# Layer 0 attention of a gated two-layer decoder: four groups in one fixed order, with own tiles and banks, and later splits

**Profile.** The page is one execution under the profiler, slowest core; times in us unless marked ns, Lnnn a source line. Parts: engine busy times, 40 slices in busy tenths (PEclk is TensorE's granted clock), DMA queues, the critical chain, the costliest instruction groups (busy, mean ns, idle before and its releaser), DMA issues.

```text
span 750.1 us, 18152 instructions
## 1 busy us (share of the span) xinstructions
PE 667.0 (89%) x6219; PEld 524.0 (70%) x6219; DVE 597.3 (80%) x1804; ACT 538.4 (72%) x1912; POOL 178.6 (24%) x205
## 2 busy tenths in 40 slices
PE   1767698969888889999999999999999999999977
PEld 1646477857776657776777867778677787777856
DVE  1766766433885999999999999999999999999774
ACT  2536222623457789888898888988988898888846
POOL 1121257000003212224131231313314132141311
PEclk9978899965999999999999999999999999999999
DMA  7700000600000000000000000000000000000000
GB/s 205 300 0 0 0 1 5 221 0 0 1 1 1 2 1 2 5 0 3 3 0 3 0 3 3 0 3 0 3 3 0 3 0 3 3 0 3 3 4 8
DMA packets 13585, 15.06 MB, mean 20 GB/s; under 512 B 2130, under 2 KB 10731, under 8 KB 13300
## 3 DMA queue, kind: packets, MB, share of 16 engines
q1 hardware_dynamic: 11024, 13.74, 5.3%
q10 hardware_dynamic: 2532, 0.95, 0.5%
HBM read 13.64 MB, written 1.05 MB: 20 GB/s over the span
## 4 chain that ended last, share of the span: by engine, by line
PE 73%; issue 12%; DVE 5%; ACT 4%; POOL 2%; ACTq 1%; DMA 1%; POOLq 0%; DVEq 0%
PE bank L1685 7%; PE bank L1653 7%; PE bank L1642 5%; PE bank L1516 5%; PE bank L1569 4%; PE bank L1518 4%; PE bank L1517 4%; PE bank L1671 4%; PE bank L1583 4%; PE bank L1435 4%; PE bank L1590 4%; PE bank L1576 3%; PE bank L1451 3%; PE bank L1552 2%; PE bank L1444 2%
## 5 line engine op out<-in xcount | busy, mean ns | idle before, releaser
L467 POOL TENSOR_TENSOR merge_region<-merge_region,late_region 128x512 f32<-128x512 f32 x64 | 71.7, 1120 | 106.3 <-DVE late_region L1137 106.3
L662 ACT ACTIVATE merge_region<-bank,late_region 128x128 f32<-128x128 f32 x256 | 89.8, 391 | 0.1
L711 ACT ACTIVATE early_region<-bank,late_region 128x64 f32<-128x64 f32 x256 | 76.5, 336 | 0.1
L483 POOL TENSOR_TENSOR early_region<-early_region,late_region 128x512 f32<-128x512 f32 x32 | 34.4, 1076 | 148.7 <-DVE late_region L1246 148.7
L1685 PEld LDWEIGHTS bank<-expert_region,early_region 128*128 128x128 f32 x512 | 62.9, 192 | 4.7 <-ACT early_region L729 0.9
L1685 PE MATMUL bank<-expert_region,early_region 128*128 128x128 f32 x512 | 64.0, 275 | 0.4 <-ACT early_region L729 0.4
L1653 PE MATMUL bank<-expert_region,w1n 128*128 128x512 f32 x128 | 63.8, 603 | 0.0
L662 ACT ACTIVATION_READ_ACCUMULATOR merge_region<-bank,late_region 128x1 f32 x256 | 59.3, 232 | 0.0
L711 ACT ACTIVATION_READ_ACCUMULATOR early_region<-bank,late_region 128x1 f32 x256 | 58.8, 230 | 0.0
L1576 PEld LDWEIGHTS bank<-ident,merge_region 128*128 128x128 f32 x256 | 31.6, 141 | 28.8 <-issue 23.9
L1132 DVE TENSOR_REDUCE late_region<-bank 128x4 f32<-128x512 f32 x64 | 43.6, 681 | 6.4 <-PE bank L1569 5.3
(11 more groups left out here) (312 smaller groups left out, 1939.2 us busy)
## 6 DMA issues: line engine op xcount, KB each, us to landing
expert_region<-in_L_ffn_TW SPq DMA_DIRECT2D x2, 2048.0 KB, 9.8
x_all<-in_x SPq DMA_DIRECT2D x4, 256.0 KB, 6.5
early_region<-in_ctx SPq DMA_DIRECT2D x4, 256.0 KB, 7.7
expert_region<-in_L_ffn_w_out SPq DMA_DIRECT2D x1, 1024.0 KB, 12.9
out_x<-w1n SPq DMA_DIRECT2D x16, 64.0 KB, 1.5
wq<-in_L_xattn_Wq SPq DMA_DIRECT2D x1, 512.0 KB
wk<-in_L_xattn_Wk SPq DMA_DIRECT2D x1, 512.0 KB
value_region<-in_L_xattn_Wv SPq DMA_DIRECT2D x1, 512.0 KB
```

Source lines behind the costliest of these rows:

```text
L467: nc.gpsimd.tensor_tensor(part, part, rinv[:, 4 * j:4 * j + 4].unsqueeze(2).to_broadcast([P, 4, S]), ALU.mult).then_inc(t["x_pn"].sem, 1)
L662: ins = nc.scalar.activation(Pm[:, 4 * j + h, :], bank[S_BANK[j]][:, h * S:(h + 1) * S], ACT.Exp, bias=nmx[:, 4 * j + h:4 * j + h + 1], ac ...
L711: ins = nc.scalar.activation(P2[:, g, at], bank[T_BANK[g]][:, at], ACT.Exp, bias=nm2[:, g, h:h + 1], accum_out=den[:, g, h:h + 1])
```

**Timings so far.**

- measured times: 752.52, 752.72, 754.52 us; median 752.72 us
- the profiled execution: 751.92 us, span 750.1 us
- busy PE, DVE, ACT, POOL in the span: 667.0, 597.3, 538.4, 178.6 us
- mean granted TensorE clock: 0.949
- layer 0 attention with its loads: from the start to about 95 us
- mix stage: about 95 to 129 us
- feed-forward stage of layer 0: about 129 to 195 us
- layer 1: from about 195 us

**Computes.**

```python
def _L0_xattn_ref(encoder_hc, decoder_hq, w_sim, b_sim, W_qv, b_qv):
    d = encoder_hc.shape[-1]
    w1, w2, w3 = (w_sim[:d], w_sim[d:2 * d], w_sim[2 * d:])
    Sim = (encoder_hc @ w1)[:, :, None] + (decoder_hq @ w2)[:, None, :] + jnp.einsum('bid,bjd->bij', encoder_hc * w3, decoder_hq) + b_sim[0]
    A = jax.nn.softmax(Sim, axis=2)
    hq_hat = jnp.einsum('bij,bjd->bid', A, decoder_hq)
    Batt = jax.nn.softmax(jnp.max(Sim, axis=2), axis=1)
    hc_bar = jnp.einsum('bi,bid->bd', Batt, encoder_hc)[:, None, :]
    hc_hat = jnp.broadcast_to(hc_bar, encoder_hc.shape)
    feats = jnp.concatenate([encoder_hc, hq_hat, encoder_hc * hq_hat, encoder_hc * hc_hat], axis=-1)
    return feats @ W_qv + b_qv
...
def _L0_ffn_ref(hidden_states, gate_w1, gate_b1, gate_w2, gate_b2, W1, b1, W2, b2, TW1, Tb1, TW2, Tb2):
    x = hidden_states
    h = jax.nn.relu(jnp.einsum('bsh,oh->bso', x, gate_w1) + gate_b1)
    g = (jnp.einsum('bso,eo->bse', h, gate_w2) + gate_b2).mean(axis=1)
    mW1 = W1 + jnp.einsum('be,efh->bfh', g, TW1)
    mW2 = W2 + jnp.einsum('be,ehf->bhf', g, TW2)
    ...
    u = jax.nn.gelu(jnp.einsum('bsh,bfh->bsf', x, mW1) + mb1[:, None, :])
    return jnp.einsum('bsf,bhf->bsh', u, mW2) + mb2[:, None, :]
...
x = x + jnp.tanh(g_xattn[0]) * _L0_xattn_ref(_layernorm(x, axis=-1), ctx_1024, ...)
x = x + jnp.tanh(g_ffn[0]) * _L0_ffn_ref(_layernorm(x, axis=-1), ...)
x = x + jnp.tanh(g_xattn[1]) * _L1_xattn_ref(_layernorm(x, axis=-1), ctx_1024, ...)
x = x + jnp.tanh(g_ffn[1]) * _L1_ffn_ref(_layernorm(x, axis=-1), ...)
```

**Change tried.**

- All four groups are in flight at once, each with its own tiles and two PSUM banks. There is no loop any more: each engine has one fixed order of the stages of the four groups.
- Work of a group: centring is no longer an operation of its own (the mean goes into the square as its bias and into one scale operation); the context is read in place and not copied; the first and the fourth feature share one product, with a weight made for each batch, so that a batch takes three matmuls for its projection and not four; the spread maximum is a transpose and not a matmul; the bias is added to x ahead of time on POOL. POOL also takes the softmax scaling and the third feature from DVE, and ACT the copy of the turned weights.
- Loads: x and context by pairs of groups, each with its own signal; the feed-forward weights of layer 0 are loaded by SP behind them and turned only near the end of the attention.
- The maxima of the projection weights move from the end of the attention into the mix stage, the scales worked out from them to the start of the feed-forward stage, and `upper` of block n comes after batch n + 2 and not after batch n.
- In layer 1's first steps half of the weight preparation moves some stages later.

```diff
-        flows = [Flow() for _ in range(2)]
+        flows = [Flow() for _ in range(B // GB)]
...
-            w.bank = bank[4 * i:4 * i + 4]
+            w.bank = bank[2 * i:2 * i + 2]
...
+            def row_weights(g):
+                w = flows[g]
+                pool.wait_ge(a["a_rA"].sem, g + 1)
+                nc.gpsimd.tensor_tensor(w.A, w.A, w.rA.unsqueeze(2).to_broadcast([P, GB, S]), ALU.mult)\
+                    .then_inc(a["a_A"].sem, 1)
...
-            with act.Fori(0, B // GB // 2) as i:
-                for stage in (squared_in, transposed, exp_rows, exp_batch, attended, squared_out, normed, gate_hidden):
-                    stage(2 * i, flows[0]), stage(2 * i + 1, flows[1])
+            squared_in(0), squared_in(1), squared_in(2), squared_in(3), context_turned(0), turned_in(0)
+            context_turned(1), turned_in(1), context_turned(2), turned_in(2), context_turned(3), turned_in(3)
+            exp_rows(0), exp_rows(1), exp_rows(2), exp_rows(3), weights_turned(0), exp_batch(0), exp_batch(1)
+            weights_turned(1), weights_turned(2), weights_turned(3), attended(0), attended(1), attended(2)
...
-            act.wait_ge(scales_up.sem, 1)
             for b in range(B):
                 gelu(b, b % NS)
-                if b < SPLITS:
-                    upper(b)
+                if b == 2:
+                    act.wait_ge(scales_up.sem, 1)
+                if 2 <= b < SPLITS + 2:
+                    upper(b - 2)
...
-                nc.vector.tensor_tensor(w.centred, src, wide(w.mean), ALU.subtract).then_inc(made.sem, 1)
...
+            def norm(dst, w, made):
+                for q in range(GB):
+                    ins = nc.vector.tensor_scalar(dst[:, q, :], w.x[:, q, :], w.mean[:, q:q + 1], w.rstd[:, q:q + 1],
+                                                  ALU.add, ALU.mult)
+                ins.then_inc(made.sem, 1)
...
-            for n, w in enumerate((wq1[:, :], wk1[:, :], wv1, value_region[:, H * DH:])):
-                nc.vector.reduce_max(p_max[:, n:n + 1], w, AX.X, apply_absolute_value=True)
...
             for s in range(NS):
                 stage_weights(s, s)
+                if s == 1:
+                    projection_scales()
...
+            def project(g):
+                w = flows[g]
...
-                    for c, feat in enumerate((w.hcT, w.hqT, w.feat3, w.feat4)):
-                        ins = mm(w.bank[3][:, q * S:(q + 1) * S], feat[:, q, :], wqv[:, c, :], start=(c == 0), stop=(c == 3))
+                    to = w.bank[1][:, q * S:(q + 1) * S]
+                    mm(to, w.hqT[:, q, :], wqv[:, 1, :], start=True, stop=False)
+                    mm(to, w.feat3[:, q, :], wqv[:, 2, :], start=False, stop=False)
+                    ins = mm(to, w.hcT[:, q, :], w.w_enc[:, q, :], start=False, stop=True)
...
                 if at(i, -2):
-                    spread_max_weights(), turn(0, 1, 2, 3, 4, 5, 6, 7, 8, 9, 10, 11, 12, 13, 14, 15, 16, 17, 18, 19), pe.wait_ge(scales_up.sem, 2)
+                    spread_max_weights(), turn(0, 1, 2, 3, 4, 5, 6, 7, 8, 9), pe.wait_ge(scales_up.sem, 2)
```

More of the change, by code:

```diff
@@ L184, in flamingo_two_layers @@
             pass
-        flows = [Flow() for _ in range(2)]
[L187 to L191, removed]
-        for i, w in enumerate(flows):
-            w.bank = bank[4 * i:4 * i + 4]
+        flows = [Flow() for _ in range(B // GB)]
+        scalars = carve(late_region)
+        shift = scalars(D)
+        for i, w in enumerate(flows):
+            w.hc, w.hcT, w.hcw, w.mrep, w.Ebatt, w.prod, w.hqT, w.feat3 = (take(GB, D) for _ in range(8))
+            w.A, w.AT, w.w_enc, w.x1n = w.hc, w.hcw, w.mrep, w.prod
+            w.squares_in, w.squares_out, w.relu = w.mrep, w.Ebatt, w.feat3
+            w.total, w.mean, w.spread, w.rstd, w.mxn, w.m, w.sumA, w.rA, w.Mn, w.sumE, w.rE, w.hb = \
+                (scalars(GB) for _ in range(12))
+            w.group = slice(GB * i, GB * (i + 1))
+            w.x = x_all[:, w.group, :]
+            w.bank = bank[2 * i:2 * i + 2]
         take = carve(early_region)
@@ L251, in flamingo_two_layers @@
         ld_const = signal("ld_const")
-        ld_x = signal("ld_x")
-        ld_c = signal("ld_c")
+        ld_x = [signal(f"ld_x{i}") for i in range(B // GB)]
+        ld_c = [signal(f"ld_c{i}") for i in range(2)]
+        ld_sim = signal("ld_sim")
         ld_l0 = signal("ld_l0")
@@ L363, in _, with load @@
             c_in = ctx_1024.rearrange("b s d -> s b d")
[L364 to L367, removed]
+            for pair in (flows[0:2], flows[2:4]):
+                for w in pair:
+                    sp.dma_start(w.x, x_in[:, w.group, :]).then_inc(ld_x[flows.index(w)].sem, 16)
+                for w in pair:
+                    sp.dma_start(c_all[:, w.group, :], c_in[:, w.group, :]).then_inc(ld_c[flows.index(w) // 2].sem, 16)
+            def load(to, fro, sig):
+                sp.dma_start(to, fro).then_inc(sig.sem, 16)
+            load(gw1, gate_w1, ld_l0)
+            load(gb1[:, :], gate_b1.rearrange("(o u) -> o u", u=1), ld_l0)
+            load(gw2[:, :], gate_w2, ld_l0)
+            load(gb2[:, :], gate_b2.rearrange("(o u) -> o u", u=1), ld_l0)
+            load(w1n[:, :, :], W1.rearrange("(c p) h -> p c h", p=P), ld_l0)
+            load(w2n[:, :], W2, ld_l0)
+            load(tb1[0:E, :], Tb1, ld_l0)
+            load(tb1[E:E + 1, :], b1.rearrange("(o f) -> o f", o=1), ld_l0)
+            load(tb2[0:E, :], Tb2, ld_l0)
+            load(tb2[E:E + 1, :], b2.rearrange("(o f) -> o f", o=1), ld_l0)
+            sp.wait_ge(ld_l0.sem, 16 * 10)
             sp.dma_start(tw1, TW1.rearrange("e (i r) h -> (e i) r h", r=R1)).then_inc(ld_tw.sem, 16)
@@ new lines, in root_in, with root_out, shifted @@
+            def root_in(g):
+                w = flows[g]
+                pool.wait_ge(a["a_var"].sem, g + 1)
+                inverse_root(w.rstd, w.spread, [P, GB]).then_inc(a["a_rstd"].sem, 1)
+            def root_out(g):
+                w = flows[g]
+                pool.wait_ge(a["a_var"].sem, B // GB + g + 1)
+                inverse_root(w.rstd, w.spread, [P, GB]).then_inc(a["a_rstd"].sem, 1)
+            def shifted(g):
+                w = flows[g]
+                pool.wait_ge(zeros.sem, 7)
+                pool.wait_ge(a["a_hc"].sem, g + 1)
+                nc.gpsimd.tensor_tensor(w.x, w.x, shift.unsqueeze(1).to_broadcast([P, GB, D]), ALU.add)\
+                    .then_inc(a["a_shift"].sem, 1)
@@ L509, in load @@
                 act.dma_start(to, fro).then_inc(sig.sem, 16)
[L511 to L517, removed]
@@ L527, in _ @@
             load(gates_raw[:, 2:4], g_ffn.partition_broadcast(P), ld_const)
+            act.dma_start(wsim[:, :], w_sim.rearrange("(c d) -> d c", c=3), allow_slow_non_contiguous=True)\
+                .then_inc(ld_sim.sem, 16)
+            load(bsim[:, :], b_sim.partition_broadcast(P), ld_sim)
+            load(bqv, b_qv.partition_broadcast(P), ld_sim)
+            load(wqv, W_qv.rearrange("(c p) o -> p c o", p=P), ld_sim)
             act.wait_ge(ld_const.sem, 32)
             nc.scalar.activation(gates[:, :], gates_raw[:, :], ACT.Tanh).then_inc(gates_up.sem, 1)
-            for w in flows:
-                nc.scalar.activation(w.relu[:, 0, 0:4], gates_raw[:, :], ACT.Copy).then_inc(a["a_relu"].sem, 1)
@@ L534, in _, with squared @@
[L534 to L544, removed]
+            def squared(scrap, source, w, done):
@@ L552, in squared_out, with squared_in @@
[L552 to L562, removed]
+            def squared_in(g):
+                act.wait_ge(a["a_mean"].sem, g + 1)
+                squared(flows[g].squares_in, flows[g].x, flows[g], a["a_ssq"])
@@ new lines, in squared_out, with turned_in, context_turned @@
+            def squared_out(g):
+                act.wait_ge(a["a_mean"].sem, B // GB + g + 1)
+                squared(flows[g].squares_out, flows[g].x, flows[g], a["a_ssq"])
+            def turned_in(g):
+                act.wait_ge(a["a_hcT_ps"].sem, g + 1)
+                nc.scalar.copy(flows[g].hcT, by_batch(flows[g].bank[1])).then_inc(a["a_hcT"].sem, 1)
+            def context_turned(g):
+                act.wait_ge(a["a_cT_ps"].sem, g + 1)
+                nc.scalar.copy(ctxT_all[:, flows[g].group, :], by_batch(flows[g].bank[0])).then_inc(a["a_cT"].sem, 1)
@@ L591, in _, with weights_turned, attended @@
-            with act.Fori(0, B // GB // 2) as i:
-                for stage in (squared_in, transposed, exp_rows, exp_batch, attended, squared_out, normed, gate_hidden):
-                    stage(2 * i, flows[0]), stage(2 * i + 1, flows[1])
+            def weights_turned(g):
+                act.wait_ge(a["a_AT_ps"].sem, g + 1)
+                nc.scalar.copy(flows[g].AT, by_batch(flows[g].bank[0])).then_inc(a["a_AT"].sem, 1)
+            def attended(g):
+                act.wait_ge(a["a_hq_ps"].sem, g + 1)
+                nc.scalar.copy(flows[g].hqT, by_batch(flows[g].bank[0])).then_inc(a["a_hqT"].sem, 1)
```

(185 more changed lines are left out.)

276 lines of the change are left out of this document (88 added, 188 removed).

**After the run.** Change in run time: -5.8%.

The changed kernel takes 710.22 us (median of 4 runs, 709.71 to 710.90) beside 753.62 us of the kernel before in the same session. The ratio is 0.942, with a 95% interval of 0.939 to 0.945: 43 us or 5.8% less.

The account below looks back on a forecast made before the run. The prediction held attention and feed-forward to be bound by waiting, not by an engine: 752.7 - 26 (attention) - 16.5 (feed-forward) - 2 (layer 1) = 708 us, 8 times in 10 between 699 and 722.

Parts of the forecast that it names:

- bound by the latency of one group's chain: Attention: each of two passes lasts about one group's chain; four groups in flight pay that once, 26 us less.
- the busiest engine then sets the pace: Attention with four groups in flight: the busiest engine decides its length, so it ends at 68 us and not 94.
- relief for DVE: Attention: centring, two products and a copy leave DVE, whose busy time falls from 53.3 us to under 40.
- matmul, lower, upper, gelu and the next matmul are in series: Feed-forward stage: upper parts two batches later break this loop; 15.6 us less, about 3.5 more from the clock, net 16.5.
- a charge of 2.5 us: Feed-forward stage: working out the scales ahead of the third staging was to cost about 2.5 us.
- the maxima fall into DVE's idle time: Mix stage: the maxima moved there were to cost nothing, 0 us.
- The slower case: Mix and feed-forward stages: TensorE staying at half clock adds 50 us, giving 758 us; slower by over 0.3% had chance 0.02.
- the later preparation gives perhaps 2: Layer 1: moving part of its preparation later was to take perhaps 2 us off.

**Why the prediction was right, and where one step was not.**

The forecast was 708 us, from 26 us less in the attention, 16.5 less in the feed-forward stage, nothing in the mix stage and 2 less in layer 1. The measured time is 710.2 us, beside 752.7 to 753.6 before. By the traces the parts are -27.9, -19.0, +0.3 and +4.6 us.

**The main cause is waiting that was taken away in two separate places.** With only the two-pass order put back into the changed kernel, the attention ended at 91.6 us and not at 67.6 and the kernel took 734.1 us: four groups in flight are worth 24 us. With only the upper half-precision parts put back behind their own batches it took 729.6 us, and with that one edit alone made in the kernel before the time fell from 755.8 to 737.8 us: the later splits are worth 18 to 19 us. Together that is the size of the whole difference; what the other parts gave (3.9 us in the attention) layer 1 took back (4.6 us). Some 4.6 us of the 24 (a rough estimate) may belong to the seam between the passes of that one order: DVE waited 9.0 us there for ACT's squares, and 4.4 in the kernel before.

**Attention, "bound by the latency of one group's chain": right.** With two groups in flight and all the cheaper work of the change, DVE was busy 41 us out of 75 and waited up to 9.0 us at a time for ACT's squares; with four in flight it did the same 41 us in 51. The forecast that the busiest engine then sets the pace, with the end at 68 us, held: DVE was busy 93% of the stretch from 16 to 56 us, and the stage ended at 67.6. It gained 27.9 and not 26 us mainly because the forecast counted from 94 us, where the kernel before ended this stage at 95.45. What was not foreseen is how little the rest of this part is worth. Fewer matmuls, no centring, products on POOL and the earlier loads together gave 3.9 us when two groups were in flight. And the move of products to POOL, which the forecast counted as relief for DVE, gave none: with the eight products back on DVE its busy time up to 67 us stayed at 45.8 us, and the kernel took 709.2 us beside 711.7 unchanged, a difference that lies mostly in layer 1.

**Feed-forward, "matmul, lower, upper, gelu and the next matmul are in series": right.** ACT's four waits for DVE's lower parts, 17.7 us, shrank to 4.7, the batches came every 2.6 us throughout, and the granted clock rose from 0.56 in the slow stretch to 1.00. The size was off by one term: 19.1 us were forecast before a charge of 2.5 us for working out the scales ahead of the third staging. The scales cost next to nothing: from the first staging copy to the first addition to x took 6.9 us after and 7.0 before, and only their spreading copy, 0.35 us, came on top. So the stage gained 19.0 and not 16.5.

**Mix, "the maxima fall into DVE's idle time": right.** The maxima of the projection weights moved from the attention into this stage, and it took 33.8 us before and 34.1 after; the spreading copy is in the 34.1. The slower case that the forecast named, 758 us if TensorE stayed at half clock through the mix and the feed-forward stage, did not come: the granted clock was 0.95 in the mix stage, as before, and 1.00 in the feed-forward stage.

**Layer 1, "the later preparation gives perhaps 2": wrong in sign.** The forecast counted on 2 us less from moving half of layer 1's weight preparation some stages later, and layer 1 took 4.6 us more. With the preparation put back in the changed kernel it took 556.9 us, beside 559.9 in the changed kernel and 555.3 before. Over eight traces of the kernels and their variants the later order costs 2 to 3 us, compared at like clock in the first 8 us of layer 1. How it does so is read from program and trace, not isolated: DVE's sums for the first batches now come in between the lower parts of the prepared weights, and PE waits 1.0 us and not 0.4 for the null keys that come last. The length also goes with the granted clock 24 to 32 us into layer 1: 0.50 in both traces of the changed kernel (559.9 and 559.6 us), 0.57 to 0.58 in three variants with the same order (557.2 to 558.2 us), 0.61 and 0.62 in two with the earlier order (556.9 and 556.5 us), and 0.79 in the kernel before (555.3 us). No run tells the order's own cost from that of this clock. Another 1.4 us go with the clock at the start of layer 1, 0.60 and not 0.79: the kernel before with only the later splits also shows 0.61, and 556.5 us. The low value came in every kernel whose feed-forward stage had no slow batches and 0.79 in the two that had them; PE idles before layer 1 in either case (3.4 us after, 3.1 before), so what lowers the clock there stays open.

That the sum came within about 2 us of the measured time is in part luck, since misses cancelled: the attention and the feed-forward stage gained 4.4 us more than forecast, layer 1 came out 6.6 us worse, and the mix stage 0.3.

**What to carry to other kernels.**

Where no engine is busy for much more than two thirds of a stage and its length is near the latency of one unit's chain, first put more units in flight in one fixed order; cheaper work is worth little until then (here 24 us, of which some 4.6 are open, against 3.9). Look for waits that go round through two in-order engines, such as an optional job on ACT that waits for DVE's answer to the step just finished: two steps of distance took 18 us off the kernel with one edit. Ask of work that is moved from DVE to POOL what DVE does meanwhile.

**What the runs showed of the hardware.**

POOL's elementwise work slows some of DVE's instructions and not others. Four scalar_tensor_tensor of 128x128 with both tensors in SBUF took 4.07 us beside three POOL products and 1.14 us with POOL idle. Two tensor_scalar of 128x512 from SBUF took 2.42 us beside POOL's additions to x, 1.2 each, where one took 0.53 with POOL idle; two reductions of the same size out of PSUM took 1.28 us beside POOL, 0.64 each, as fast as anywhere. DVE and POOL rows of the changed kernel's timeline:

```profile
18.46 4.09 POOL L461 TENSOR_TENSOR x_all<-x_all,late_region 128x512 f32<-128x512 f32 x3
19.02 2.42 DVE L902 TENSOR_SCALAR merge_region<-merge_region,wsim 128x512 f32<-128x512 f32 x2 [0.42 <-ACT merge_region L567]
...
23.55 1.45 POOL L461 TENSOR_TENSOR x_all<-x_all,late_region 128x512 f32<-128x512 f32 x1 [1.00 <-DVE merge_region L886]
23.79 1.28 DVE L907 TENSOR_REDUCE late_region<-bank 128x4 f32<-128x512 f32 x2
24.99 0.53 DVE L902 TENSOR_SCALAR merge_region<-merge_region,wsim 128x512 f32<-128x512 f32 x1
```

The Trainium skill, "SBUF — State Buffer", section "SBUF: two separate sides", says that DVE and GpSimd share one pair of SBUF ports as an exclusive lock: a DVE instruction in a two-port mode and a GpSimd instruction keep each other out for the whole of an instruction, and so do a DVE instruction with two SBUF inputs and a GpSimd instruction that reads SBUF. The traces agree for the instruction with two SBUF inputs (4.07 us beside 1.14) and for the reduction out of PSUM, which does not slow down (0.64 us each); which mode the tensor_scalar ran in, no row shows.

TensorE's granted clock went down with its pauses in the feed-forward stage. With the upper parts early, PE stood still for 1.6 to 2.5 us in each of four batches, and the clock was 0.60 there and 0.56 in the slow stretch of the kernel before, near the lower of its two levels (1.2 GHz); without these pauses the same stage ran at 1.00 (2.4 GHz). A serial loop thus costs twice, in the wait and in the matmuls: two batches behind the loop still took 4.4 us and not 2.6 in the kernel before. A low clock can also stand over a stretch without pauses: 24 to 32 us into layer 1 of the changed kernel PE was busy for all of the 8.00 us at 0.50.
